# Weights, constant rows and clears of later stages placed in the first projection, with another step order in both projections

## The chip, the cores and the metric

The kernel runs on one core of a Trainium2 chip, as one launch. The metric is device time in microseconds (us). A core has TensorE (PE, matmuls and transposes, with its weight loads as PEld), VectorE (DVE), ScalarE (ACT), GpSimd (POOL) and SyncE (SP), each with its own instruction stream; here SP does nothing but issue DMAs, and ACT and POOL can issue some as well. They meet by semaphores.

## The reference

Two transformer layers follow each other on 8192 rows of 256 values (x is 8 x 1024 x 256, float32): attention A, a routed feed-forward layer, attention B, and the same feed-forward layer again. Each adds its result to its input and begins with a layernorm of it.

```
# attention A: 16 heads of 16, 4 key and value heads, relative positions
q = (x @ Wq.T) * 0.25;  k = x @ Wk.T (repeated for 4 heads);  v = x @ Wv.T (same)
bias[b,h,q,k] = q[b,h,q] . E[clip(k - q, -127, 127) + 127]
x = x + softmax(q.k + bias) @ v @ Wo.T
# feed-forward: 32 experts, capacity C = 320 rows each, top 1
probs = softmax(x @ w_router); top1, gate; pos = running count within the expert
buf = zeros((32*C + 1, 256)).at[slot].set(x)          # rows past C are dropped
y = (silu(buf @ w_gate) * (buf @ w_up)) @ w_down
x = x + where(accepted, y[slot] * gate, 0)
# attention B: 16 heads of 16, biases on q, k, v and o
q = (x @ wq.T + bq) * 0.25;  k = x @ wk.T + bk;  v = x @ wv.T + bv
x = x + softmax(q.k) @ v @ wo.T + bo
```

## The kernel before

The program is a row of blocks, and at the end of a block all engines meet. Its order: a block that turns the weights of A (`load_transposed`: load, transpose on PE, copy to SBUF), `project` for A, `relative_parts`, `attend` A, `after_attention` A (the output projection, the router and the dispatch), `experts`, then the same for B with `project` taking in the combine of the first feed-forward layer, and a last `combine`.

**project** goes over 16 chunks of 512 rows. Of a chunk c, DVE takes the mean and variance and ACT the root (`root`), DVE writes the normed rows `xn` (`norm`), PE turns them (`turn`, 8 transposes into `pT`), ACT copies them to `xT` (`copy`), and PE multiplies by three weights: V (`pV`, 8 matmuls), q and k (`pR`). DVE adds the bias column into `full` and writes V out (`split`). ACT rounds `full` to the upper of two float32r halves (`first_parts`), POOL subtracts it for the lower half, and SP stores both (`q_parts`, `ka_parts` or `kb_parts`). The helper `chunks` takes a list of (lead, step) for each engine and writes, for every chunk c, the steps with chunk c + lead in the order of the list. In the first projection SP also clears `expert_in`, 10,240 rows of 1 KB, and the left edge of `relative_rows`. In the second projection POOL gathers the feed-forward rows (`gather`, indirect DMAs) and DVE adds them to the residual X (`combine_chunk`), two chunks ahead.

**attend** has 64 units of 16 windows. A window has two scoring passes (`pE`) of two halves each, so 4 exps on ACT of 128x512 (`exp(0)` to `exp(3)`, into `probs`), the sums over values on PE (`pO`) and the row maxima of later units (`pM` on PE, `nm` on DVE), from which SP makes rows of the query tile by way of DRAM. For B a window is two half-windows of 2 score matmuls, 2 maxima matmuls and 8 value matmuls. At the end of a unit ACT copies `pO` to `osb` (`copy_out`) and SP stores it. The helper `windows` takes (lead, period, step) and writes each step at window g where g + lead is a multiple of the period, in the order of the list. After each body of 16 units SP loads the sums, DVE inverts them, and SP stores the inverse (`load_sums`, `invert`, `store_inverse`). The tiles `qs` and `ks` have constant rows (0 and 1), set by DVE in a block of its own before each `attend`. In B, POOL adds the output bias `bo` to X (16 adds) while attention begins.

**after_attention** first turns its weight Wo in a block of its own, then goes over 16 chunks; its SP loads are `osl` (from `attended`) and `den` (from `reciprocals`).

Of the kernel before, what the change touches and what calls it, by code (L numbers as in the profile page):

```python
# [162 lines left out]
def project(nc, kind, x_dram, X, w, Q, K, V, ident, clear=None, tail=None):  # L163
# [11 lines left out]
                   " v_ready bias_row bias_mm bias_col ones passed scaled combined", x_in=2, parts_out=4, v_out=2)  # L175
    with ExitStack() as ctx:
# [30 lines left out]
        pV = psum("pV", [P, CT, nv])  # L207


        with nc.Block() as block:  # L210
            @block.sync
            def _(sp):
                if A:
                    sp.dma_start(brow[0:1, 0, 0:HD], w["E"][0:1, :]).then_inc(s["bias_in"], 16)
                    sp.dma_start(brow[0:1, 1, 0:HD], w["E"][NREL - 1:NREL, :]).then_inc(s["bias_in"], 16)
                else:
                    sp.dma_start(brow[0:1, 0, :], w["bq"].rearrange("(a n) -> a n", a=1)).then_inc(s["bias_in"], 16)
                    sp.dma_start(brow[0:1, 1, :], w["bk"].rearrange("(a n) -> a n", a=1)).then_inc(s["bias_in"], 16)
                    sp.dma_start(bv[:, :], w["bv"].rearrange("(a n) -> a n", a=1).broadcast_to([P, nv])).then_inc(s["w_in"], 16)
                    sp.wait_ge(s["w_in"], 16)  # L220

            @block.vector
            def _(dve):
                nc.vector.memset(one[:, :], 1.0)
                nc.vector.memset(vs[:, :, :, :, :, :], 1.0).then_inc(s["ones"], 1)
                dve.wait_ge(s["bias_in"], 32)
                for k in range(2 if A else 4):
                    if A:
                        dst = bprm[0:1, k, 0:nk].rearrange("o (a d j) -> o a d j", a=2, d=HD)
                        src = brow[0:1, k, 0:HD].unsqueeze(1).unsqueeze(3).broadcast_to([1, 2, HD, 2])  # L230
                    else:
                        dst = bprm[0:1, k, :].rearrange("o (d h) -> o d h", d=HD)
                        src = brow[0:1, k // 2, (k % 2) * P:(k % 2 + 1) * P].rearrange("o (h d) -> o d h", d=HD)

                    last = nc.vector.tensor_scalar(dst, src, 1.0 if A or k > 1 else 0.25, None, ALU.mult)
                last.then_inc(s["bias_row"], 1)
                dve.wait_ge(s["bias_mm"], 1)
                rows = nk if A else P
                nc.vector.tensor_copy(bcol[0:rows, 0:2 if A else 4], pT[0:rows, 0, 0:2 if A else 4]).then_inc(s["bias_col"], 1)

            @block.tensor
            def _(pe):
                pe.wait_ge(s["bias_row"], 1)
                rows = nk if A else P
                for k in range(2 if A else 4):
                    last = nc.tensor.matmul(pT[0:rows, 0, k:k + 1], bprm[0:1, k, 0:rows], one[0:1, 0:1],
                                            start=True, stop=True)
                last.then_inc(s["bias_mm"], 1)
# [1217 lines left out]
```

## Time and profile before

| | us |
|---|---|
| median of 3 runs | 4859.62 (4859.52 to 4865.02) |
| the profiled execution | 4851.05 |
| its span, first to last instruction | 4849.3 |

The profiled execution's span is divided by the stages as follows, from the starts of their first instructions in the trace. The mean granted clock of TensorE is 0.94 of full speed.

| stage | from | to |
|---|---|---|
| weights of A, bias block | 2 | 12.6 |
| project A (16 chunks) | 12.6 | 225.6 |
| relative_parts, constant rows | 225.6 | 259.0 |
| attend A | 259.0 | 2142.5 |
| Wo block, after_attention A, experts | 2142.5 | 2612.0 |
| weights of B, bias block | 2612.0 | 2630.3 |
| project B (16 chunks) | 2630.3 | 2866.1 |
| constant rows | 2866.1 | 2886.6 |
| attend B | 2886.6 | 4283.4 |
| Wo block, after_attention B, experts, combine | 4283.4 | 4849.3 |

How to read the rows: a busy time of an engine sums its instructions in a stretch; in the timeline a row is one instruction or a run of like ones, with what the engine waited for in brackets. A wait is put down to the last semaphore that came.

### The profile page before, as it was taken

How to read it: one execution, taken by the hardware profiler on the slowest of the kernel's cores; microseconds unless marked ns; L12 is line 12 of the kernel's file. 1: busy time of each engine (PE TensorE's matmuls, PEld its weight loads, DVE VectorE, ACT ScalarE, POOL GpSimd, SP SyncE). 2: the span in 40 equal slices, each digit the busy share in tenths (PEclk: the TensorE clock that was granted, in tenths of full speed). 3: DMA queues.
4: the chain of work that ended last, by engine and by line, in shares of the span. 5: the costliest groups of instructions: out<-in, count | busy, mean ns of one | idle time of the engine just before them, and what ended most of it. 6: DMA issues, size and time to landing. Idle time of an engine off the chain costs nothing. (4 is left out here: it accounts for less than half of the span.)

```text
span 4849.3 us, 86388 instructions
## 1 busy us (share of the span) xinstructions
PE 4284.8 (88%) x30186; PEld 2269.7 (47%) x30186; DVE 3417.9 (70%) x7327; ACT 2918.7 (60%) x5516; POOL 1412.3 (29%) x1694
## 2 busy tenths in 40 slices
PE   7679999999999999968797859999999999965991
PEld 4345555555555555537464533333333333345661
DVE  5477777777777777737123869999999999935223
ACT  2247777777777777746111216888888888844110
POOL 3334444444444444416101851000000000016005
PEclk9769999999999999988898978999999999987996
DMA  6678888888888888836453762222222222233654
GB/s 207 213 234 261 263 269 253 263 261 267 264 260 263 271 252 260 260 104 206 148 178 117 275 197 53 69 63 65 69 67 67 63 65 69 51 116 105 182 177 153
DMA packets 589469, 846.55 MB, mean 175 GB/s; under 512 B 67896, under 2 KB 467248, under 8 KB 589081
## 3 DMA queue, kind: packets, MB, share of 16 engines
q1 hardware_dynamic: 576792, 808.74, 54.9%
q0 software_dynamic: 12288, 32.80, 2.2%
q8 instruction: 223, 3.65, 0.3%
q14 instruction: 166, 1.35, 0.1%
HBM read 466.57 MB, written 375.41 MB: 174 GB/s over the span
## 5 line engine op out<-in xcount | busy, mean ns | idle before, releaser
L893 ACT ACTIVATE Aa_probs<-Aa_pE 128x512 f32<-128x512 f32 x2048 | 1120.8, 605 | 446.3 <-PE Aa_pE L714 400.8
L818 DVE TENSOR_REDUCE Ba_nm<-Ba_pM 128x1 f32<-128x1024 f32 x1024 | 1236.1, 1221 | 88.9 <-PE Ba_pM L737 80.7
L893 ACT ACTIVATE Ba_probs<-Ba_pE 128x512 f32<-128x512 f32 x2048 | 1119.7, 595 | 195.2 <-PE Ba_pE L691 67.1
L821 DVE TENSOR_REDUCE Aa_mpart<-Aa_pM 128x1 f32<-128x512 f32 x1024 | 704.0, 688 | 384.1 <-PE Aa_pM L749 372.4
L749 PE MATMUL Aa_pM<-Aa_ks,Aa_qs 62*128 62x512 f32 (+3 forms) x2688 | 839.9, 397 | 5.6 <-DVE Aa_mpart L828 2.2
L737 PE MATMUL Ba_pM<-Ba_ks,Ba_qs 62*128 62x512 f32 x2048 | 757.9, 451 | 47.7 <-DMA Ba_ks<-kb_parts 44.0
L691 PE MATMUL Ba_pE<-Ba_qs,Ba_ks 64*128 64x512 f32 x2048 | 747.4, 444 | 0.0
L777 PE MATMUL Ba_pO<-Ba_probs,Ba_vals 128*32 128x256 f32 x8192 | 655.0, 391 | 60.2 <-ACT Ba_osb L914 59.8
L699 PE MATMUL Aa_pE<-Aa_qs,Aa_ks 64*128 64x512 f32 (+3 forms) x2048 | 648.2, 376 | 4.5 <-DMA Aa_qs<-maxima 2.8
L699 PEld LDWEIGHTS Aa_pE<-Aa_qs,Aa_ks 64*128 64x128 f32 x2048 | 336.2, 184 | 509.3 <-ACT Aa_probs L893 493.5
L777 PE MATMUL Aa_pO<-Aa_probs,Aa_vals 128*32 128x512 f32 x4096 | 545.8, 605 | 9.6 <-ACT Aa_probs L893 6.9
L875 POOL TENSOR_TENSOR Aa_near<-Aa_near,Aa_nm 128x1152 f32<-128x1152 f32 x256 | 539.2, 2106 | 0.0
L828 DVE CUSTOM_DVE_ANT_0 Aa_near<-Aa_pM,Aa_bias 128x384 f32<-128x384 f32 (+1 forms) x1024 | 525.2, 513 | 7.3 <-DMA Aa_bias<-relative_rows 7.3
L691 PEld LDWEIGHTS Ba_pE<-Ba_qs,Ba_ks 64*128 64x128 f32 x2048 | 307.2, 185 | 411.5 <-ACT Ba_probs L893 369.4
L714 PE MATMUL Aa_pE<-identF,Aa_near 128*128 128x128 f32 x2816 | 449.3, 286 | 0.0
L749 PEld LDWEIGHTS Aa_pM<-Aa_ks,Aa_qs 62*128 62x128 f32 x2688 | 431.6, 188 | 28.3 <-DVE Aa_mpart L821 10.0
L1116 POOL IOTA Bo_eint<- 128x32 int32 x1 | 0.2, 154 | 1361.6 <-POOLq L63 1361.6
L861 POOL COPY Aa_relsb<-Aa_relsb 128x256 f32<-128x256 f32 x512 | 195.4, 400 | 645.4 <-ACT Aa_relsb L901 645.1
L714 PEld LDWEIGHTS Aa_pE<-identF,Aa_near 128*128 128x128 f32 x2816 | 297.3, 141 | 167.3 <-issue 157.2
L777 PEld LDWEIGHTS Ba_pO<-Ba_probs,Ba_vals 128*32 128x32 f32 x8192 | 162.2, 108 | 428.8 <-ACT Ba_probs L893 302.7
L901 ACT COPY Aa_relsb<-Aa_pE 128x508 f32<-128x508 f32 x512 | 302.9, 592 | 82.8 <-PE Aa_pE L762 62.6
L737 PEld LDWEIGHTS Ba_pM<-Ba_ks,Ba_qs 62*128 62x128 f32 x2048 | 311.6, 188 | 65.7 <-issue 45.7
(247 smaller groups left out, 5032.0 us busy)
## 6 DMA issues: line engine op xcount, KB each, us to landing
Aa_bias<-relative_rows SPq DMA_DIRECT2D x512, 384.0 KB, 5.7
relative_rows<-Aa_relsb SPq DMA_DIRECT2D x512, 382.0 KB, 5.4
Aa_qs<-q_parts SPq DMA_DIRECT2D x384, 64.0 KB, 3.6
Aa_ks<-ka_parts SPq DMA_DIRECT2D x192, 128.0 KB, 5.9
Ba_qs<-q_parts SPq DMA_DIRECT2D x384, 64.0 KB, 2.3
Ba_ks<-kb_parts SPq DMA_DIRECT2D x192, 128.0 KB, 4.4
q_parts<-Ap_parts SPq DMA_DIRECT2D x32, 512.0 KB, 2.8
attended<-Aa_osb SPq DMA_DIRECT2D x64, 256.0 KB, 6.5
```

What stands on the lines that cost most here:

```text
L691: nc.tensor.matmul(out, keys[:, h // 2, w * P:(w + 1) * P], qs[row:row + K2M, u % BODY, h // 2, :], start=True, stop=True).then_inc(s["pe_ ...
L699: last = nc.tensor.matmul(out[:, cols], keys[:, v, w * P:(w + 1) * P], qs[row:row + K2M, u % BODY, h // 2, cols], start=True, stop=True)
L714: last = nc.tensor.transpose(pE[:, at_ring["s", g, n] % RING, b * P:(b + 1) * P], near[:, u % BANDS, HEADS[n], b, (r + 1) * P:(r + 2) * P] ...
L737: last = nc.tensor.matmul(out, query, keys[:, h // 2, half * HALF:(half + 1) * HALF], start=True, stop=True)
L749: last = nc.tensor.matmul(out[:, (c % 4) * P:(c % 4 + m) * P], query, keys[:, v, first * P:(first + m) * P], start=True, stop=True)
L777: last = nc.tensor.matmul(pO[h * VW:(h + 1) * VW, queries], vals[:, jj, w, 0 if A else h, :], probs[:, g % 2, h, queries], start=(w == 0 a ...
L818: nc.vector.reduce_max(nm[:, u % 2, at:at + 1], both, AX.X, negate=True).then_inc(s["max_free"], 1)
L821: nc.vector.reduce_max(mpart[:, u % 2, at, 0:1], first, AX.X).then_inc(s["max_free"], 1)
L828: nc.vector.tensor_tensor_reduce(out=near[:, u % BANDS, h, qb, lo:lo + len(blocks) * P], in0=second[:, far:HALF], in1=bias[:, r % BIASES, ...
L875: last = nc.gpsimd.tensor_tensor(three, three, m[:, rest].unsqueeze(2).broadcast_to([P, 3, 3 * P]), ALU.add)
L893: nc.scalar.activation(probs[:, g % 2, HEADS[n], :], pE[:, at_ring["s", g, n] % RING, :], ACT.Exp).then_inc(s["pe_free"], 1)
L901: nc.scalar.copy(relsb[:, g % 4, :, 0:NREL2], pE[:, at_ring["r", g] % RING, 0:2 * NREL2] .rearrange("p (q c) -> p q c", q=2)).then_inc(s[" ...
```

## The change

1. The block of bias columns is no longer a block of its own: its steps stand at the head of the projection's block, in both projections.
2. Project A loads five later weights (Wo of A, wq, wk, wv, wo of B; 256 KB each) and the table E, by DMAs that ACT issues. PE turns them in 10 slabs of two transposes, plus E, and ACT copies them to tiles that live to the end, all ahead of ACT's first root. DVE makes the relative parts in the first `split`, and SP places them after the chunks. POOL sets the constant rows of `qs` and `ks` once, which now live through both attentions. The blocks that did this before are gone: the weights of B, both Wo blocks, `relative_parts`, and the constant rows ahead of each `attend`.
3. In both projections PE's order becomes V, q, turn of the next chunk, k, and ACT's: root, round q, copy of the next chunk, round k.
4. The clears of `expert_in` move from project A to SP's queue in attend A, one of 16 every 32 windows, from a 1 KB row of zeros that is read many times.
5. ACT issues the first keys of each attention at the block's start, and SP skips them.
6. In attend B `copy_out` moves from behind the first exp of a unit's second window to behind the third exp of its first window. In A it stays.
7. The last body's sums, inverse and store move from the end of `attend` into `after_attention`, where the loads of chunk 14 on wait for them; the router weight is loaded behind the first chunks' loads.
8. In attend B POOL's adds of `bo` wait for the first `ms` (the value that the first query rows are made of).

```diff
-        with nc.Block() as block:
-            @block.sync
...
+        pw = psum("pw", [P, 2, 4, P]) if A else None
+        slabs = [(k, a) for k in range(len(later)) for a in range(2)] if A else []
...
-                    rows = buf.rearrange("(b h p r) d -> b h p (r d)", b=B, h=2, p=P)
-                    sp.dma_start(rows[b, half], zeros[:, 0:rows.shape[3]]).then_inc(zeroed, 16)
...
+                if A:
+                    sp.wait_ge(s["e_low"], 1)
+                    for p in range(2):
+                        for at, part in enumerate((0, 1, 0)):
+                            row = 64 * p + at * HD
+                            sp.dma_start(rel[row:row + HD, :].bitcast(F32),
+                                         eparts[:, part, :].bitcast(F32)).then_inc(s["e_placed"], 16)
...
                 def split(c, half, b):
+                    if isinstance(c, int) and c == 0:
+                        dve.wait_ge(s["bias_col"], 1)
+                        if A:
+                            relative_parts()
...
-                chunks(act, [(1, root), (0, first_parts), (1, copy)])
+                if A:
+                    for k, (weight, _, _) in enumerate(later):
+                        act.dma_start(raws[k][:, :, :], weight.rearrange("(a p) d -> p a d", p=P)).then_inc(s["raw_in"], 16)
...
+                    for n, (k, a) in enumerate(slabs):
+                        _, to, view = later[k]
+                        act.wait_ge(s["raw_turned"], n + 1)
+                        for half in range(2):
+                            dst, src = view(to[:, half, a * P:(a + 1) * P], pw[:, n % 2, half, :])
+                            last = nc.scalar.copy(dst, src)
+                        last.then_inc(s["raw_copied"], 1)
...
+                chunks(act, [(1, root), (0, first_parts(0, 2)), (1, copy), (0, first_parts(2, M))])
...
                 if A:
+                    nc.gpsimd.memset(ks[:, :, :, :].bitcast(F32), 1.0)
+                    nc.gpsimd.memset(qs[:, :, :, :].bitcast(F32), 0.0).then_inc(s["preset"], 1)
...
-                chunks(pe, [(0, multiply), (1, turn)])
+                bias_turns(pe)
+                if A:
+                    pe.wait_ge(s["raw_in"], 16 * (len(later) + 2))
+                    for n, (k, a) in enumerate(slabs):
+                        wait(pe, s["raw_copied"], n - 1)
+                        for half in range(2):
+                            last = nc.tensor.transpose(pw[:, n % 2, half, :], raws[k][:, a, half * P:(half + 1) * P], ident[:, :])
+                        last.then_inc(s["raw_turned"], 1)
...
+                chunks(pe, [(0, multiply), (0, products_of(0, 2)), (1, turn), (0, products_of(2, len(products)))])
...
-        with nc.Block() as block:
-            @block.vector
-            def _(dve):
-                for half in (32, 96):
-                    nc.vector.memset(ks[half:half + 32, :, :, :].bitcast(F32), 1.0)
-                    nc.vector.memset(qs[half:half + 32, :, :, :].bitcast(F32), 0.0)
...
+                def clear_rows(g):
+                    zeros, zeroed, buf = clear
+                    part = g // (UNITS * WIN // (2 * B))
+                    sp.dma_start(buf.rearrange("(b p r) d -> b p r d", b=2 * B, p=P)[part],
+                                 zeros[:, 0:D].unsqueeze(1).broadcast_to([P, E * CAP // (2 * B * P), D])).then_inc(zeroed, 16)
...
                     pool.wait_ge(s["bias_row"], 16)
+                    pool.wait_ge(s["ms_ready"], 1)
...
-                        + [(0, 1, exp(0))] + ([] if A else [(-WIN - 1, WIN, copy_out)]) + [(0, 1, exp(1))]
-                        + ([(-WIN, WIN, copy_out)] if A else [])
-                        + [(0, 1, exp(2)), (0, 1, exp(3)), (LEAD_TURN, WIN, copy_max)])
+                        + [(0, 1, exp(0)), (0, 1, exp(1))]
+                        + ([(-WIN, WIN, copy_out), (0, 1, exp(2))] if A else [(0, 1, exp(2)), (-WIN, WIN, copy_out)])
+                        + [(0, 1, exp(3)), (LEAD_TURN, WIN, copy_max)])
...
-        woT = sb("woT", [P, 2, D])
-        load_transposed(nc, f"{kind}o", [(w["o"], woT, as_is)], identF)
...
                     b, half = divmod(c, 2)
+                    if b == B - 1 and half == 0:
+                        sp.wait_ge(s["rd_out"], 16)
```

The first place is PE at the head of project A and its first chunks (`pw` holds the turned later weights, `raw` and `eraw` the loaded ones, `bprm` the bias rows). Before:

```order
L246 MATMUL Ap_pT<-Ap_one,Ap_bprm 64x1 x2
L210 UNCONDITIONAL_BRANCH
L399 UNCONDITIONAL_BRANCH
L406 MATMUL Ap_pT<-identF,Ap_xn 128x128 x8
L415 MATMUL Ap_pV<-Ap_wvT,Ap_xT 128x64 x8
L421 MATMUL Ap_pR<-Ap_xT,Ap_wqT 128x512 x4
L421 MATMUL Ap_pR<-Ap_xT,Ap_wkT 64x512 x2
L406 MATMUL Ap_pT<-identF,Ap_xn 128x128 x8
```

And after the change:

```order
L253 MATMUL Ap_pT<-Ap_one,Ap_bprm 64x1 x2
L492 MATMUL Ap_pw<-identF,Ap_raw 128x128 x20
L496 MATMUL Ap_pw<-identF,Ap_eraw 16x128
L497 MATMUL Ap_pw<-identF,Ap_eraw 16x127
L461 MATMUL Ap_pT<-identF,Ap_xn 128x128 x8
L470 MATMUL Ap_pV<-Ap_wvT,Ap_xT 128x64 x8
L481 MATMUL Ap_pR<-Ap_xT,Ap_wqT 128x512 x4
L461 MATMUL Ap_pT<-identF,Ap_xn 128x128 x8
L481 MATMUL Ap_pR<-Ap_xT,Ap_wkT 64x512 x2
```

22 transposes stand ahead of the first chunk's turn, and in each chunk the turn of the next has moved ahead of the two k matmuls.

The second place is ACT at the same point: its DMAs, the copies of the slabs, the root (`rstd`), and the first chunk. Before:

```order
L361 ACT_TABLE_LOAD
L361 ACTIVATE Ap_rstd<-Ap_rstd 128x4
L366 COPY Ap_xT<-Ap_pT 128x1024
L361 ACTIVATE Ap_rstd<-Ap_rstd 128x4
L372 CAST Ap_parts<-Ap_full 128x512 x2
L372 CAST Ap_parts<-Ap_full 64x512 x2
L366 COPY Ap_xT<-Ap_pT 128x1024
```

And after the change, from the last of its DMAs:

```order
L413 DMA Ap_eraw<-in_L_attn_a_E_dram 127x16
L419 ACT_TABLE_LOAD
L419 COPY woTA<-Ap_pw 128x128 x4
L419 COPY wqTB<-Ap_pw 128x128 x4
L419 COPY wkTB<-Ap_pw 128x128 x4
L419 COPY wvTB<-Ap_pw 128x128 x4
L419 COPY woTB<-Ap_pw 128x128 x4
L423 COPY Ap_eT<-Ap_pw 16x255
L393 ACT_TABLE_LOAD
L393 ACTIVATE Ap_rstd<-Ap_rstd 128x4
L398 COPY Ap_xT<-Ap_pT 128x1024
L393 ACTIVATE Ap_rstd<-Ap_rstd 128x4
```

The first root now stands behind 21 copies and a second table load; in the chunks the copy of `xT` has moved between the roundings of q and k.

The third place is ACT in attend B from one unit to the next: the exps into `probs`, the copy of `pO` into `osb` and, once a unit, the rounding of the maxima (`mT`). Before, four rows make a unit:

```order
L914 COPY Ba_osb<-Ba_pO 128x512
L893 ACTIVATE Ba_probs<-Ba_pE 128x512 x11
L908 CAST Ba_mT<-Ba_pE 32x128
L893 ACTIVATE Ba_probs<-Ba_pE 128x512 x21
L914 COPY Ba_osb<-Ba_pO 128x512
```

And after the change:

```order
L963 COPY Ba_osb<-Ba_pO 128x512
L942 ACTIVATE Ba_probs<-Ba_pE 128x512 x13
L957 CAST Ba_mT<-Ba_pE 32x128
L942 ACTIVATE Ba_probs<-Ba_pE 128x512 x19
L963 COPY Ba_osb<-Ba_pO 128x512
```

The copy has moved ahead of two exps; nothing else in the unit's order has.

## Rows read from the trace of the kernel before

**Rows 1.** Windows by stage: stretch, length, busy us (instructions) by engine, clock, DMA share, GB/s.
```profile
core 0: us, PE busy (x) PEld busy (x) DVE busy (x) ACT busy (x) POOL busy (x), PEclk, DMA share, GB/s
70.00:155.00 85.00, 72.29 (x220) 41.65 (x219) 45.89 (x139) 21.28 (x36) 30.14 (x24) 0.74 0.74 235
155.00:206.00 51.00, 40.50 (x177) 22.01 (x175) 32.22 (x92) 17.57 (x29) 25.09 (x20) 1.00 0.86 276
317.00:2133.00 1816.00, 1804.17 (x12678) 952.40 (x12677) 1398.53 (x4256) 1365.29 (x2666) 844.10 (x991) 1.00 0.83 254
2934.00:4274.00 1340.00, 1279.85 (x12361) 486.75 (x12359) 1228.80 (x1140) 1153.22 (x2174) 0.00 (x0) 1.00 0.25 63
```

**Rows 2.** Timeline at the start of project A: start, us, engine, line, operation.
```profile
12.58 7.92 SPq L276 DMA_DIRECT2D Ap_xin<-in_L_attn_a_x_dram  x3
12.59 1.28 ACT L361 ACT_TABLE_LOAD   x1 [12.59 <-PEq L210]
18.27 0.20 ACT L361 ACTIVATE Ap_rstd<-Ap_rstd 128x4 f32<-128x4 f32 x1 [4.40 <-DVE Ap_rstd L153]
```

**Rows 3.** Timeline from the weights of B to project B's first gather.
```profile
2612.04 0.38 SPq L100 DMA_DIRECT2D B_raw<-in_L_attn_b_wq_dram  x1
...
2618.74 0.91 DVE L123 COPY Bp_wkT<-B_w_pt 128x128 f32<-128x128 f32 x4 [0.36 <-PE B_w_pt L110]
...
2630.27 1.05 POOL L388 DMA_INDIRECT Bp_yt<-expert_out,gidx  x1 [302.00 <-POOLq L210]
```

**Rows 4.** The tile pV of project A: instructions, ns min/median/max, first and last start.
```profile
L415 PE MATMUL Ap_pV<-Ap_wvT,Ap_xT x256: 275/275/476, 23.2 to 206.1; 128*128 128x64 f32 x128
```

**Rows 5.** Timeline of one chunk of project A at full clock, PE and DVE.
```profile
172.98 2.00 PE L415 MATMUL Ap_pV<-Ap_wvT,Ap_xT 128*128 128x64 f32 x16 [2.12 <-ACT Ap_xT L366]
...
178.40 1.93 PE L421 MATMUL Ap_pR<-Ap_xT,Ap_wkT 128*64 128x512 f32 x4
...
180.26 1.09 PE L406 MATMUL Ap_pT<-identF,Ap_xn 128*128 128x128 f32 x8
180.46 1.40 DVE L351 TENSOR_SCALAR Ap_full<-Ap_pR,Ap_bcol 64x512 f32<-64x512 f32 x2 [1.17 <-PE Ap_pR L421]
...
183.47 2.00 PE L415 MATMUL Ap_pV<-Ap_wvT,Ap_xT 128*128 128x64 f32 x16 [2.12 <-ACT Ap_xT L366]
...
185.00 1.38 DVE L158 TENSOR_SCALAR Ap_xn<-Ap_xin,Ap_mv,Ap_rstd 128x256 f32<-128x256 f32 x4
```

**Rows 6.** Timeline between project A and attend A, SP's queue.
```profile
225.64 0.36 SPq L479 DMA_DIRECT2D e_raw<-in_L_attn_a_E_dram  x1
...
258.96 2.68 SPq L594 DMA_DIRECT2D Aa_qs<-q_parts  x6
```

**Rows 7.** Timeline from attend A to after_attention A, SP's queue.
```profile
2133.20 0.33 SPq L651 DMA_DIRECT2D attended<-Aa_osb  x1
...
2147.80 0.64 SPq L991 DMA_DIRECT2D Ao_osl<-attended  x1
```

**Rows 8.** The tile pV of project B: instructions, ns min/median/max, first and last start.
```profile
L415 PE MATMUL Bp_pV<-Bp_wvT,Bp_xT x256: 379/379/793, 2647.1 to 2847.0; 128*128 128x256 f32 x128
```

**Rows 9.** Timeline in one chunk of project B: the turn on PE, the combine's add on DVE.
```profile
2763.15 1.04 PE L406 MATMUL Bp_pT<-identF,Bp_xn 128*128 128x128 f32 x8
...
2766.09 1.96 DVE L325 TENSOR_TENSOR X<-X,Bp_yt 128x1024 f32 x1 [0.24 <-DVE Bp_yt L321]
```

**Rows 10.** Timeline from the constant rows of B into attend B.
```profile
2866.11 5.18 DVE L561 MEMSET Ba_ks<- 32x6144 f32 x1 [11.06 <-issue]
...
2886.60 0.36 SPq L668 DMA_DIRECT2D Ba_bo<-in_L_attn_b_bo_dram  x1
2889.90 36.89 POOL L882 TENSOR_TENSOR X<-X,Ba_bo 128x1024 f32<-128x1024 f32 x16 [32.87 <-DMA Ba_bo<-in_L_attn_b_bo_dram]
```

**Rows 11.** Waits in attend B, 2934 to 4275: us in total, times, longest.
```profile
PE Ba_pO L777 <- ACT Ba_osb L914: 59.8, 63, 1.0
```

**Rows 12.** Timeline at a unit's boundary in attend B, ACT and PE.
```profile
3419.04 0.58 ACT L914 COPY Ba_osb<-Ba_pO 128x512 f32<-128x512 f32 x1
...
3419.68 0.64 PE L777 MATMUL Ba_pO<-Ba_probs,Ba_vals 128*32 128x256 f32 x8 [0.93 <-ACT Ba_osb L914]
```

More of the change, by code:

```diff
@@ L160, in normalize_steps, with project @@
     last.then_inc(s["xn_ready"], 1)
-def project(nc, kind, x_dram, X, w, Q, K, V, ident, clear=None, tail=None):
+def project(nc, kind, x_dram, X, w, Q, K, V, ident, clear=None, tail=None, turned_w=None, ahead=None):
     A = kind == "A"
@@ L213, in _, with bias_columns @@
+        def bias_columns(dve):
+            nc.vector.memset(one[:, :], 1.0)
+            nc.vector.memset(vs[:, :, :, :, :, :], 1.0).then_inc(s["ones"], 1)
+            dve.wait_ge(s["bias_in"], 32)
+            for k in range(2 if A else 4):
                 if A:
-                    sp.dma_start(brow[0:1, 0, 0:HD], w["E"][0:1, :]).then_inc(s["bias_in"], 16)
-                    sp.dma_start(brow[0:1, 1, 0:HD], w["E"][NREL - 1:NREL, :]).then_inc(s["bias_in"], 16)
-                else:
[L217 to L220, printed above, removed]
@@ L222, in _ @@
-            @block.vector
-            def _(dve):
[L224 to L248, printed above, removed]
+                    dst = bprm[0:1, k, 0:nk].rearrange("o (a d j) -> o a d j", a=2, d=HD)
+                    src = brow[0:1, k, 0:HD].unsqueeze(1).unsqueeze(3).broadcast_to([1, 2, HD, 2])
+                else:
+                    dst = bprm[0:1, k, :].rearrange("o (d h) -> o d h", d=HD)
+                    src = brow[0:1, k // 2, (k % 2) * P:(k % 2 + 1) * P].rearrange("o (h d) -> o d h", d=HD)
@@ new lines, in bias_columns, with bias_turns @@
+                last = nc.vector.tensor_scalar(dst, src, 1.0 if A or k > 1 else 0.25, None, ALU.mult)
+            last.then_inc(s["bias_row"], 1)
+            dve.wait_ge(s["bias_mm"], 1)
+            rows = nk if A else P
+            nc.vector.tensor_copy(bcol[0:rows, 0:2 if A else 4], pT[0:rows, 0, 0:2 if A else 4]).then_inc(s["bias_col"], 1)
+        def bias_turns(pe):
+            pe.wait_ge(s["bias_row"], 1)
+            rows = nk if A else P
+            for k in range(2 if A else 4):
+                last = nc.tensor.matmul(pT[0:rows, 0, k:k + 1], bprm[0:1, k, 0:rows], one[0:1, 0:1],
+                                        start=True, stop=True)
+            last.then_inc(s["bias_mm"], 1)
@@ L928, in in_steps, with after_attention @@
                 step(k + ahead)
[L931 removed]
+def after_attention(nc, kind, x_dram, X, OV, RD, w, woT, identF, BUF, gate, gidx, sent, before):
     A = kind == "A"
```

215 lines of the change are left out of this document (129 added, 86 removed).

## Prediction

> **What bounds the kernel now.** I read the table of windows by stage first, to see which engine is full where. In attention A, TensorE is busy for 1804 of 1816 us at the full clock; in attention B for 1280 of 1340, with DVE at 1229 and ACT at 1153 close behind [rows 1]. There little is to be had except from a wait of PE. Project A is another matter: between 70 and 155 us the granted clock is 0.74, between 155 and 206 it is 1.00 with the same work [rows 1]. Then I read the timelines between the stages, since a block waits there for one chain while all other engines stand still. The reader is to see the start times: from the load of E to attention A's first query load 33.3 us pass [rows 6], from the last store of attention A to the first load behind it 14.6 [rows 7], from the load of B's weights to the first gather 18.2 [rows 3], from the constant rows to attention B 20.5 [rows 10]. The change works on these seams, and on the order within a chunk.
>
> **The change part by part.** Durations are those of the profiled execution, 4851.05 us (span 4849.3); the median is 8.6 above it, and I add that at the end.
>
> *Start of project A: +10.* ACT's first root stood at 18.27 [rows 2]. Now 1.31 MB of weights are loaded beside the first x (0.5 MB a chunk, three chunks issued at once [rows 2]). At the 276 GB/s of a full stretch [rows 1], 2.4 MB take 8.5 us; the loads start some 2 to 3 us earlier, as the bias block is gone, and I let them land at 20. Then come 10 slabs. In the turning of B's weights, four transposes with their copies follow each other in 0.91 + 0.36 = 1.27 us [rows 3], so a slab of two is 0.64 and ten are 6.4; E takes about 1, and the second table load 1.28 [rows 2]. The root comes at 28.7, +10. Low bound +4 (weights land at 17, some slabs beside them), high +16 (they land at 24 and ACT copies slower than DVE). POOL's constant rows (10,240 columns) lie beside this: by DVE's 5.18 us for 6144 columns [rows 10] they are 9 us, by POOL's own adds (36.89/16 per 1024 columns [rows 10]) 23; POOL's first work waits for the first products behind 33 us, so they cost nothing; uncovered they would be 9 to 23.
>
> *Chunks of project A: −43.* The V matmuls go from 23.2 to 206.1 as starts of records; the last record starts 1.7 behind its chunk's first, so the period is (206.1 − 1.7 − 23.2)/15 = 12.1 [rows 4]. At full clock it is 183.47 − 172.98 = 10.49, of which PE waits 2.12 for ACT's copy of the turned rows [rows 5]. The clock itself cost 85 − 220/(177/51) = 21.6 us in the slow stretch (220 matmul groups at the rate of the fast one [rows 1]). In the new order the k matmuls stand between the turn and V, 1.93 us [rows 5], and cover the copy. PE alone would then need 10.49 − 2.12 = 8.4. But a loop through DVE is longer: from the start of the k bias add to the end of the next norm 185.00 + 1.38 − 180.46 = 5.92, then a handover of 0.1, the turn of 1.09, the k matmuls of 1.93, and 0.13 until DVE starts on them (180.33 to 180.46) [rows 5]: 9.2. With the clock full, 15 × (12.1 − 9.2) = −43. With the clock as before, the 21.6 stay nearly whole: −23. I take the first, since the idle stretches of PE shrink from 2.1 us to pieces under one. The Trainium skill, page "TensorE: Matmul & The Clock Gate", section "HAM oscillation — how this bites in real kernels", says that pauses between bursts of matmuls bring the clock down to half, and that bursts without pauses keep it; by it the sum is the −43. By the row alone both are open, since 0.74 and 1.00 were granted to one and the same order.
>
> *Project A to attention A: −29.5.* The 33.3 us [rows 6] go. Six DMAs that place the relative parts stay, in SP's queue behind the chunks; six of the query loads issue in 2.68 [rows 6], and with their landing I put 3.8 back. DVE's three operations and the turn of E lie in the first chunk, where DVE has room. The first keys from ACT's queue and fewer waits ahead of them: −1 more (0 to −2).
>
> *Attention A: 0.* Its SP queue gets 16 clears, 10.5 MB beside 254 GB/s × 1816 us = 461 MB, at a DMA share of 0.83 [rows 1]; the cover is the sixth of the DMA time that is free. If none were hidden, 10.5 MB at 254 GB/s would be 41 us. I take 0, as PE idles for 12 us in the whole stretch, and no more.
>
> *End of attention A: −9; the same in B: −10.* 14.6 us lie between the last store and the first load [rows 7]: the sums' load, inverse and store, then the block that turns Wo. Now the first load waits for the last store's landing and the block's end alone, for which I let 5.6 and, in B with its shorter chain of 13.9, 3.9 remain. The sums and their inverse are needed by chunk 14 of 16 only, behind most of that stage's work; if that cover were gone, up to the 9 would come back, as a wait of chunk 14's load.
>
> *Start of project B: −17.5.* 18.2 us go [rows 3]; 0.7 remains for the block. The bias columns now lie beside the first gather's landing, about 7 us as well; if they were late, +3.
>
> *Chunks of project B: +4.5.* The period is (2847.0 − 3.3 − 2647.1)/15 = 13.1 [rows 8] (V's run lasts 3.7, its last record starts 3.3 behind). DVE sets it, not ACT's copy: the add of the combine takes 1.96 there [rows 9]. The loop from DVE's norm through PE back to DVE's bias add gets the turn and its handover inside where only the products were, and at most 1.04 a chunk [rows 9] is lost, 15.6; against it DVE's adds move to where POOL splits less. From −8 (they get that back and half as much) to +25 (the turn whole, and the clock below full for a third of it); I take 0.3 a chunk.
>
> *Project B to attention B: −19.5.* The 20.5 us of constant rows [rows 10] go, 1 us is added by the longer queue. In the fill, keys load beside queries, −2.3. POOL's 16 adds of bo (36.89 us [rows 10]) now start when the first query rows are made, beside the first 37 us of the loop. If DVE's maxima were slowed there by half, +18 at most; I take 0, as POOL's adds ran beside the first maxima before as well.
>
> *Loop of attention B: −18.* At a unit's boundary PE's first value matmuls wait 0.93 us for the copy of pO [rows 12], 59.8 us in 63 units [rows 11]. The copy (0.58 [rows 12]) must stand between exps in any place. What its later place cost is the rest: 0.93 − 0.58 = 0.35, of which I let 0.28 go, × 63 = −18. Bounds: all of 59.8 less a remnant, −45; and +5 if the exp pushed back by the copy makes PE wait for it as long.
>
> Sum: 10 − 43 − 29.5 − 1 − 9 − 10 − 17.5 + 4.5 − 19.5 − 2.3 − 18 = −135.3. From the profiled execution that gives 4716; on the median, **4724**.
>
> **The rivals.**
> *The clock of project A still alternates.* For it: half the stage ran at 0.74 though PE was busy 72 of 85 us [rows 1]. Against it: the wait that the change fills is the longest one of a chunk. It gives 4724 + 20 = 4744.
> *Project B gets a longer loop.* The copy that the order covers isn't what bounds B: its DVE loop does, and it gets longer by up to 1.04 a chunk, and PE's pause grows, so that its clock may fall too. Against it: DVE has slack beside PE in part of the chunk. +18, so 4742.
> *The clears slow attention A.* For it: DMA engines at 0.83, and 1 KB pieces. Against it: PE never waits long. +15 to +41: 4739 to 4765.
> *The new place of copy_out gains nothing*, as ACT is the tighter engine at the boundary: +18, so 4742.
> *The other side: attention B falls to the lower clock.* POOL's adds and ACT's copy now stand at other places, and a pause of PE there might take the clock to 0.5. A half-window is 1340/1024 = 1.31 us with 1.25 of PE [rows 1], and at half the clock would be up to 2.5, so 1.2 longer; from 135/1.2 = 112 of the 1024 on, the change is slower than before. Against it: that stretch is at 1.00 throughout, with pauses of 0.93 us in it.
>
> **How the numbers follow.** The forecast holds with 0.62 (its own range 4702 to 4744), A's clock 0.17, project B 0.10, the clears 0.05, copy_out 0.04, the other side 0.02. The bounds of the terms, mainly +16 and −8 of project B, +4 and +16 of the start, −45 of the loop, reach to 4694 below; above, two of the rivals together reach 4768. Within 0.2% (10 us) is about what a measurement of this kernel can't tell from no change; no case but a mix of several lies there, so 0.01; slower is the other side's 0.02, faster 0.97.
>
> **What would show it.** Right: first V of project A near 33 us, its period 9.2 and a granted clock of 1.00; one block from chunk 16 to attention A in under 10 us; no weights' block between experts and project B; a wait of PE for osb near 0.65 a unit in B; attention A's length unchanged at 64 units. Wrong: a granted clock of 0.7 to 0.8 in project A, a period over 14 in project B, idle PE behind DMA in attention A, or a wait of the first chunks of after_attention for the sums.

## The result and the profile after

The changed kernel takes 4733.57 us (median of 4 runs, 4732.28 to 4735.95) against 4859.57 before: a ratio of 0.9739 (95% interval 0.9723 to 0.9754), 126 us faster. The forecast was 4724, its range 4694 to 4768. The profiled executions differ by less, 4849.3 to 4734.2 us of span, 115.1: before was profiled in an execution 8.5 under its median, after in one 2.4 above its. The terms below are taken from the two profiles, by the start of the first and last instruction of a stage.

| stage | forecast | measured | from |
|---|---|---|---|
| start to the first V of project A | +10 | +8.8 | 23.2 to 32.0 |
| chunks of project A | −43 | −41.1 | 181.2 to 140.1 |
| last V of A to the first exp of attend A | −30.5 | −29.1 | 112.4 to 83.3 |
| loop of attend A | 0 | −0.4 | 1814.0 to 1813.6 |
| its last exp to the first load behind it | −9 | −9.1 | 17.0 to 7.9 |
| from there to the first V of project B | −17.5 | −13.1 | 499.3 to 486.2 |
| chunks of project B | +4.5 | +16.4 | 196.6 to 213.0 |
| last V of B to the first exp of attend B | −21.8 | −23.0 | 90.1 to 67.1 |
| loop of attend B | −18 | −14.5 | 1338.7 to 1324.2 |
| its last exp to the first load behind it | −10 | −9.0 | 16.3 to 7.3 |
| all behind | 0 | −1.0 | 560.5 to 559.5 |
| sum | −135.3 | −115.1 | |

The windows by stage of the changed kernel (columns as in [rows 1]):

```profile
32.00:70.00 38.00, 36.37 (x143) 20.65 (x144) 25.67 (x80) 11.50 (x21) 15.15 (x13) 0.90 0.63 184
70.00:155.00 85.00, 77.91 (x336) 41.99 (x335) 61.84 (x200) 32.68 (x57) 47.08 (x38) 1.00 0.93 273
255.00:2069.00 1814.00, 1803.40 (x12673) 953.14 (x12672) 1398.79 (x4258) 1364.49 (x2664) 844.48 (x993) 1.00 0.85 261
2563.00:2776.00 213.00, 180.24 (x600) 107.64 (x601) 169.32 (x356) 51.38 (x90) 145.65 (x110) 0.95 0.67 242
2843.00:4167.00 1324.00, 1282.45 (x12338) 488.19 (x12337) 1232.24 (x1140) 1153.32 (x2173) 25.78 (x12) 1.00 0.26 64
```

In the same 85 us of project A, 336 groups of matmuls are done instead of 220, and the clock is 1.00 instead of 0.74; in the first 38 us of the chunks it is 0.90. Attend A has two points more of DMA share and the same length. In project B PE is idle for 33 of 213 us and its clock is below full.

The two pV tiles (instructions, ns, first and last start), to be set beside [rows 4, 8]:

```profile
L470 PE MATMUL Ap_pV<-Ap_wvT,Ap_xT x256: 275/275/476, 32.0 to 173.8; 128*128 128x64 f32 x128
L470 PE MATMUL Bp_pV<-wvTB,Bp_xT x256: 379/379/792, 2563.1 to 2779.4; 128*128 128x256 f32 x128
```

By the same working as in the forecast the periods are 9.34 and 14.2 us; they were 12.1 and 13.1.

The timeline at the start of project A, and of one chunk at full clock:

```profile
19.29 5.46 PE L492 MATMUL Ap_pw<-identF,Ap_raw 128*128 128x128 f32 x20 [4.26 <-DMA Ap_eraw<-in_L_attn_a_E_dram]
25.66 1.28 ACT L393 ACT_TABLE_LOAD   x1
26.95 0.21 ACT L393 ACTIVATE Ap_rstd<-Ap_rstd 128x4 f32<-128x4 f32 x1
...
126.56 2.00 PE L470 MATMUL Ap_pV<-Ap_wvT,Ap_xT 128*128 128x64 f32 x16 [0.33 <-ACT Ap_xT L398]
128.03 1.40 DVE L146 BATCH_NORM_STATS2 Ap_stats<-Ap_xin 128x6 f32<-128x256 f32 x4 [0.27 <-DMA Ap_xin<-in_L_attn_a_x_dram]
132.34 1.09 PE L461 MATMUL Ap_pT<-identF,Ap_xn 128*128 128x128 f32 x8 [0.30 <-DVE Ap_xn L158]
135.63 2.00 PE L470 MATMUL Ap_pV<-Ap_wvT,Ap_xT 128*128 128x64 f32 x16 [0.33 <-ACT Ap_xT L398]
```

The weights have landed at 19.29 (20 was forecast), the 20 transposes take 5.46, the second table load stands right ahead of the root. In the chunk, PE's wait of 2.12 for the copy [rows 5] has become 0.33, and a chunk takes 135.63 − 126.56 = 9.07.

One chunk of project B, PE, DVE and POOL:

```profile
2691.16 3.62 PE L470 MATMUL Bp_pV<-wvTB,Bp_xT 128*128 128x256 f32 x16
2691.36 0.75 DVE L382 TENSOR_SCALAR Bp_full<-Bp_pR,Bp_bcol 128x512 f32<-128x512 f32 x1 [0.88 <-PE Bp_pR L481]
2692.02 2.31 DVE L346 TENSOR_TENSOR Bp_yt<-Bp_yt,gate 128x1024 f32<-128x1024 f32 x1
2694.58 1.96 DVE L350 TENSOR_TENSOR X<-X,Bp_yt 128x1024 f32 x1 [0.24 <-DVE Bp_yt L346]
2699.34 1.43 DVE L158 TENSOR_SCALAR Bp_xn<-X,Bp_mv,Bp_rstd 128x256 f32 x4
2700.83 1.09 PE L461 MATMUL Bp_pT<-identF,Bp_xn 128*128 128x128 f32 x8 [2.63 <-DVE Bp_xn L158]
2701.76 3.60 PE L481 MATMUL Bp_pR<-Bp_xT,wkTB 128*128 128x512 f32 x8
2705.40 0.75 DVE L382 TENSOR_SCALAR Bp_full<-Bp_pR,Bp_bcol 128x512 f32<-128x512 f32 x1 [0.88 <-PE Bp_pR L481]
```

Here is the loop: from one last bias add to the next, 2691.36 to 2705.40, every row behind the V matmuls starts when the one above it (or a small step left out) has ended: DVE's combine, statistics and norm until 2700.77, then the turn, then the k matmuls, 14.04 us. PE waits 2.63 for the normed rows, where before it waited 1.53 for ACT's copy.

### The profile page after: what moved, and what is told of

Its sections match the earlier page's. It is cut to its first block and busy times, and to the rows that moved or that the text cites. A ratio compares the mean times of both kernels' runs of the same rounds, so it can differ in the third digit from the quotient of the medians.

```text
span 4734.2 us, 86241 instructions
## 1 busy us (share of the span) xinstructions
PE 4272.2 (90%) x30186; PEld 2258.8 (48%) x30186; DVE 3376.5 (71%) x7298; ACT 2923.3 (62%) x5538; POOL 1418.5 (30%) x1696
## 5 line engine op out<-in xcount | busy, mean ns | idle before, releaser
L795 PE MATMUL Aa_pM<-attend_k,attend_q 62*128 62x512 f32 (+3 forms) x2688 | 838.3, 396 | 3.5 <-DVE Aa_mpart L874 2.0
L783 PE MATMUL Ba_pM<-attend_k,attend_q 62*128 62x512 f32 x2048 | 759.6, 452 | 26.8 <-DMA attend_q<-q_parts 23.0
L737 PE MATMUL Ba_pE<-attend_q,attend_k 64*128 64x512 f32 x2048 | 749.6, 445 | 0.0
L745 PE MATMUL Aa_pE<-attend_q,attend_k 64*128 64x512 f32 (+3 forms) x2048 | 649.0, 376 | 4.4 <-DMA attend_q<-maxima 2.7
L745 PEld LDWEIGHTS Aa_pE<-attend_q,attend_k 64*128 64x128 f32 x2048 | 336.6, 185 | 509.3 <-ACT Aa_probs L942 493.0
L737 PEld LDWEIGHTS Ba_pE<-attend_q,attend_k 64*128 64x128 f32 x2048 | 307.8, 185 | 412.4 <-ACT Ba_probs L942 370.4
L795 PEld LDWEIGHTS Aa_pM<-attend_k,attend_q 62*128 62x128 f32 x2688 | 431.8, 188 | 25.7 <-DVE Aa_mpart L867 9.7
L783 PEld LDWEIGHTS Ba_pM<-attend_k,attend_q 62*128 62x128 f32 x2048 | 312.1, 188 | 44.8 <-DMA attend_q<-q_parts 23.8
```

What stands on the lines that cost most here:

```text
L737: nc.tensor.matmul(out, keys[:, h // 2, w * P:(w + 1) * P], qs[row:row + K2M, u % BODY, h // 2, :], start=True, stop=True).then_inc(s["pe_ ...
L745: last = nc.tensor.matmul(out[:, cols], keys[:, v, w * P:(w + 1) * P], qs[row:row + K2M, u % BODY, h // 2, cols], start=True, stop=True)
L783: last = nc.tensor.matmul(out, query, keys[:, h // 2, half * HALF:(half + 1) * HALF], start=True, stop=True)
L795: last = nc.tensor.matmul(out[:, (c % 4) * P:(c % 4 + m) * P], query, keys[:, v, first * P:(first + m) * P], start=True, stop=True)
```

## The experiments

Each kernel is the changed one with one edit (run 12 has three); times are medians of 4 runs, ratios are to the kernel before, measured beside them. Differences are from the 4736.11 of run 1, which was measured together with runs 2 to 4; the kernel before had a median of 4852.5 there and of 4857 beside the later runs, so of the medians a difference of some 5 us shows nothing by itself.

**1. The changed kernel again.** 

> The changed kernel once more, as the measure for the others. If its profile is typical, project A has a period near 9.3 us at a granted clock of 0.97 and project B one near 14.2; time about 4734 us. If the two earlier profiles were only samples of a clock that comes and goes, one of the two periods differs by over 0.5 us.

4736.11 us, ratio to before 0.9759 (0.9743 to 0.9775); periods 9.31 and 14.15, each stage within 1.1 us of the first profile but the last one (2.5). The profile is typical. The granted clock of project A's chunks is 1.00 throughout here.

**2. Project B in the old order.**

```diff
-  chunks(pe, [(0, multiply), (0, products_of(0, 2)), (1, turn), (0, products_of(2, len(products)))])
+  chunks(pe, [(0, multiply), (0, products_of(0, len(products))), (1, turn)])       # in B; ACT alike
```

> Project B alone gets the old order (PE: V, q, k, turn; ACT: root, all roundings, copy), all else stays changed. Theory (the new order lengthens the loop through DVE in project B): its period goes from 14.2 back to 13.0, PE waits 1.5 us a chunk for the copy of xT again, and the kernel is 16 us faster, about 4717. Rival (project B lost through something else, such as the merged bias block or the clock): the period stays near 14.2 and the time within 4 us of 4734.

4724.90 us, 0.9736 (0.9717 to 0.9756). Period and wait, from the tile and the waits view (who waits for whom, us, times, longest):

```profile
L471 PE MATMUL Bp_pV<-wvTB,Bp_xT x256: 379/379/794, 2565.4 to 2766.1; 128*128 128x256 f32 x128
...
PE Bp_pV L471 <- ACT Bp_xT L398: 22.6, 15, 1.5
```

The stage is back to 197.4 us (13.16 a chunk), 14.8 less than in run 1, and the wait for the copy is back. The theory holds: the order costs project B these 15 us. The runs spread from 4717 to 4733, and the median shows 11 of them.

**3. The combine in one pass.** DVE's multiply and add become four fused instructions.

```diff
-  nc.vector.tensor_tensor(yt[:, half, :, :], yt[:, half, :, :], gate[...], ALU.mult)
-  nc.vector.tensor_tensor(rows, rows, yt[:, half, :, :], ALU.add)
+  for t in range(CT):
+      nc.vector.scalar_tensor_tensor(out=row, in0=yt[:, half, t, :], scalar=at, in1=row, op0=ALU.mult, op1=ALU.add)
```

> In project B DVE's two passes of the combine (multiply by the gate, 2.0 us; add to X, 2.0 us, with a handover of 0.24) become four fused instructions of one pass each, the form that the last stage has (485 ns for 128x256, so 1.9 us, or about 2.6 if POOL's work beside them slows them by a third). The order is the new one. Theory (the loop through DVE sets the period of 14.05): the loop shrinks by 1.9 to 2.6, so that PE's own 11.5 to 11.8 is reached or nearly so, 15 x 2.2 = 33 us faster, about 4701. Rival (the granted clock of 0.95 and PE's chain set it): under 5 us faster.

4726.16 us, 0.9735 (0.9718 to 0.9751), 10 us less; the stage takes 201.9, a chunk 13.46. The four instructions (timeline, beside POOL's subtractions):

```profile
2676.57 3.72 DVE L351 SCALAR_TENSOR_TENSOR X<-Bp_yt,gate,X 128x256 f32 x4
```

They take 0.93 each where the last stage has 485 ns. The loop shrank by 0.8 and the period by 0.7, so DVE's loop sets it; but the edit couldn't show much, since something doubles what DVE does there (run 6 shows what).

**4. Project A in the old order.** The edit of run 2, for A.

> Project A alone gets the old order, all else stays changed (the clears of expert_in are in attend A). Theory (the order gave the 41 us of project A, by covering the copy and by keeping the clock up): the period goes from 9.3 to 12.1, the clock to under 0.9, about 4774. Rival 1 (the order gave only the 2.1 us wait, and the clock's fall had to do with the clears beside it): period 10.5 at full clock, about 4752. Rival 2 (the moved clears gave it): within 5 us of 4734.

4792.69 us, 0.9870 (0.9853 to 0.9886), 57 us more, and more than any theory said. Project A's windows:

```profile
32.00:70.00 38.00, 33.49 (x100) 19.61 (x100) 19.36 (x58) 8.88 (x16) 11.32 (x9) 0.82 0.49 140
70.00:155.00 85.00, 69.63 (x261) 39.49 (x260) 53.12 (x157) 25.45 (x45) 36.41 (x29) 0.88 0.71 210
155.00:225.00 70.00, 57.93 (x186) 33.62 (x187) 37.19 (x110) 19.28 (x33) 27.60 (x22) 0.77 0.62 182
```

The clock is below full from end to end, the period 12.85, the stage 53.1 longer. So the clock falls without the clears beside it too (rival 1 falls), and the moved clears are not the gain (rival 2). The old order pauses PE each chunk and here pays for it a second time by the clock. It doesn't always: the kernel before, in the same order, had the full clock not only from 155 us on [rows 1] but also before the stretch at 0.74:

```profile
30.00:70.00 40.00, 31.71 (x141) 17.43 (x140) 27.43 (x82) 14.26 (x24) 20.10 (x16) 1.00 0.85 270
```

What decides between the two is not shown. The profile, at 4801.23 the slowest of the four runs, holds 12.9 us more in attend B, by a single stall (last section).

**5. The gate on ACT.** ACT multiplies by the gate behind its copy; DVE only adds.

```diff
+  last = nc.scalar.activation(yt[:, half, t, :], yt[:, half, t, :], ACT.Identity,
+                              scale=gate[:, c * CT + t:c * CT + t + 1])
```

> In project B ACT multiplies the gathered rows by the gate (four instructions of 128x256 in place of DVE's one pass), behind the copy of xT; DVE only adds. New order, ACT's steps written out per chunk. Theory (DVE's loop of 14.05 sets the period): it loses 2.31 + 0.24, so PE's 11.5 bounds, or up to 12 where ACT is late; 15 x 2.2 = 33 us faster than the changed kernel (4735), about 4702, with PE's wait for xn near 0.3 a chunk. Rival (POOL's subtractions slow whatever DVE does beside them, by as much in all): DVE's add grows and under 15 us are won.

4712.21 us, 0.9705 (0.9688 to 0.9722), 24 us less; the stage takes 191.3, a chunk 12.75.

```profile
2668.35 0.51 ACT L395 ACTIVATE Bp_yt<-Bp_yt,gate 128x256 f32<-128x256 f32 x1 [1.38 <-DMA Bp_yt<-expert_out,gidx]
...
2669.12 1.23 DVE L346 TENSOR_TENSOR X<-X,Bp_yt 128x1024 f32 x1 [2.19 <-ACT Bp_yt L395]
```

DVE's loop does set the period, but the edit put a new wait in it: ACT waits for the last gather, DVE for ACT, 2.19. And the add takes 1.23 here: POOL's next subtraction, which waits for ACT too, starts 0.33 behind it, at 2669.45.

**6. POOL's subtractions cut to 16 columns.** 

> In project B POOL subtracts only 16 of 512 columns of each lower half, and the others stay zero, so the queries and keys of attention B have less precision. Theory (POOL's subtractions, 6 us a chunk, double DVE's two-input instructions beside them): multiply and add of the combine fall from 2.0 to 1.23 us each, the period from 14.1 to 12.3, about 27 us faster, 4708. Rival (they take 2 us for another reason, such as the gathers that write the same tile): they stay at 2.0 and the period at 14.

4704.49 us, 0.9690 (0.9673 to 0.9707), 32 us less; a chunk takes 12.29. The groups by line of the combine (times, busy us, mean ns, idle before), the changed kernel first:

```profile
L346 DVE TENSOR_TENSOR Bp_yt<-Bp_yt,gate 128x1024 f32<-128x1024 f32 x14 | 28.2, 2013 | 0.0
L350 DVE TENSOR_TENSOR X<-X,Bp_yt 128x1024 f32 (+1 forms) x14 | 27.9, 1995 | 3.0 <-DVE Bp_yt L346 2.9
```

```profile
L350 DVE TENSOR_TENSOR X<-X,Bp_yt 128x1024 f32 (+1 forms) x15 | 18.4, 1225 | 3.0 <-DVE Bp_yt L346 2.9
L346 DVE TENSOR_TENSOR Bp_yt<-Bp_yt,gate 128x1024 f32<-128x1024 f32 x15 | 18.3, 1217 | 0.0
```

The gathers into the same tile are still there, so the rival falls: POOL's subtractions take these from 1.22 to 2.0 us. Without them the period is 1.86 shorter, 28 us of the stage; the two passes are 1.57 of it.

**7. The clears back in project A.**

```diff
+  sp.dma_start(rows[b, half], zeros[:, 0:rows.shape[3]]).then_inc(zeroed, 16)      # in clear_rows of project A
```

> The 16 clears of expert_in are back in project A's SP queue, as long rows from a zeros tile of 5 KB per partition; the new order stays. Theory (the DMA engines, 0.92 busy in project A's chunks now, have no room left): 10.5 MB at 270 GB/s are paid there, 20 to 38 us slower, about 4763, with DVE waiting for x; attend A stays at 1814. Rival (they fit in): within 5 us of 4735.

4745.33 us, 0.9772 (0.9754 to 0.9789). The window and the waits for x in project A, then the same wait in run 1:

```profile
70.00:155.00 85.00, 73.44 (x319) 40.16 (x320) 56.77 (x186) 30.90 (x53) 43.96 (x36) 1.00 1.00 320
...
DVE Ap_stats L146 <- DMA Ap_xin<-in_L_attn_a_x_dram: 14.9, 12, 2.0
```

```profile
DVE Ap_stats L146 <- DMA Ap_xin<-in_L_attn_a_x_dram: 5.1, 9, 1.2
```

The stage is 9.5 us longer and the DMA share 1.00: the engines are full. The rate rose to 320 GB/s, which the theory took as fixed at 270: of the 39 us that 10.5 MB take at that rate, 9.5 were paid. Attend A is the same without them (1813.4), so the move is worth some 10 us and costs nothing.

**8. copy_out back behind the first exp.**

```diff
-  [(0, 1, exp(0)), (0, 1, exp(1)), (0, 1, exp(2)), (-WIN, WIN, copy_out), (0, 1, exp(3))]
+  [(0, 1, exp(0)), (-WIN - 1, WIN, copy_out), (0, 1, exp(1)), (0, 1, exp(2)), (0, 1, exp(3))]
```

> copy_out of attend B is back behind the first exp of the second window, all else changed. Theory (its place gave the 14.5 us of the loop): the loop from first to last exp takes 1338.7 again, PE waits 0.93 us for osb in each unit, about 4749. Rival (the gain came from the adds of bo, the constant rows or the keys): within 4 us of 4735.

4751.66 us, 0.9787 (0.9770 to 0.9804), 16 us more. The waits in the loop, then those of the changed kernel:

```profile
PE Ba_pO L823 <- ACT Ba_osb L963: 59.8, 63, 1.0
```

```profile
PE Ba_pO L823 <- ACT Ba_probs L942: 40.0, 63, 0.6
```

The loop takes 1343.5, 19.3 more than after and 4.8 more than before. So the place of the copy is worth 19 to 20 us, 0.3 in each of 63 units, as in the two wait rows (59.8 − 40.0); the other 4.8 fit POOL's adds, which now lie in the loop (run 10).

**9. The first chunk ahead of the slabs.** On PE the slabs stand behind the first turn, on ACT behind the first copy.

```diff
-  chunks(pe, [(0, multiply), (0, products_of(0, 2)), (1, turn), (0, products_of(2, len(products)))])
+  chunks(pe, [(0, multiply), (0, products_of(0, 2)), (1, turn), (1, turn_slabs), (0, products_of(2, len(products)))])
```

> The 10 slabs and E stand behind the first chunk's turn on PE and behind its copy on ACT, instead of ahead of the first root. Theory (the start is late by work that stands in front of the first chunk: 5.5 us of transposes, 6 us of copies, a second table load): the first V comes at 28 instead of 32.5, about 4 us faster, 4731. Rival (the start is late since x lands behind the weights): first V within 1.5 us of 32.5.

4730.85 us, 0.9747 (0.9720 to 0.9774).

```profile
L489 PE MATMUL Ap_pV<-Ap_wvT,Ap_xT x256: 275/275/421, 28.6 to 169.5; 128*128 128x64 f32 x128
```

The first V comes at 28.6 and the last 4 us earlier: nearly half of the late start (23.2 to 32 or 33) is the work in front of the first chunk. The rest is the transposes themselves, which still stand ahead of the first V.

**10. The adds of bo one to a unit.**

```diff
-  pool.wait_ge(s["ms_ready"], 1)
   for t in range(0, NT, CT):
+      pool.wait_ge(s["ms_ready"], 1 + t // CT)
```

> In attend B POOL's 16 adds of bo are given one to a unit, each behind that unit's ms, so that none lies beside DVE's making of ms. Theory (POOL's adds held that small DVE operation up, by 2.3 us in the profile of the changed kernel and by 14.5 in one other): its longest instruction falls under 0.3 us, 2 us faster in the profile, and up to 12 in an execution that has the long one. Rival (16 units now have an add beside DVE's maxima, which slows them): loop of attend B longer than 1326.

4734.81 us, 0.9753 (0.9727 to 0.9779): no difference in the time. The tile ms here, after the change, and in run 4 (ns min/median/max):

```profile
L891 DVE TENSOR_TENSOR Ba_ms<-Ba_nm,Ba_ms x64: 174/175/177, 2835.2 to 4135.9; 128x16 fp32r<-128x16 f32 x64
```

```profile
L891 DVE TENSOR_TENSOR Ba_ms<-Ba_nm,Ba_ms x64: 174/175/2283, 2831.3 to 4135.8; 128x16 fp32r<-128x16 f32 x64
```

```profile
L891 DVE CAST Ba_ms<-Ba_nm x64: 174/175/14504, 2888.8 to 4205.4; 128x16 fp32r<-128x16 f32 x64
```

The long instruction is gone and the loop takes 1320.5, 3.7 less than after the change and 3.0 less than in run 1, near the 4.8 of run 8; against run 1 the other stages took 2.7 more, so that the span is the same.

**11. The gather earlier, the gate behind the root.**

```diff
-  chunks(pool, [(2, gather), (0, split)], loop=False)
+  gather(0, 0, 0)
+  chunks(pool, [(3, gather), (0, split)], loop=False)
+  chunks(act, [(1, root), (2, scale_rows), (0, first_parts(0, 2)), (1, copy), (0, first_parts(2, M))], loop=False)
```

> As the run with the gate on ACT, but the gathers go out three chunks ahead instead of two, and ACT's multiplying stands behind the root, where ACT is idle. Theory (there ACT and DVE waited 1.6 to 2.2 us a chunk for the last gather): the wait is gone, the period comes to PE's 11.5 to 11.8, 15 x 1.0 = 15 us faster than the 4712 there, about 4697. Rival (DVE's add now lies beside POOL's subtractions and takes 2.0 again): period 12.2, about 4704.

4700.92 us, 0.9684 (0.9657 to 0.9711).

```profile
L478 PE MATMUL Bp_pV<-wvTB,Bp_xT x256: 378/379/793, 2565.6 to 2746.8; 128*128 128x256 f32 x128
...
L346 DVE TENSOR_TENSOR X<-X,Bp_yt 128x1024 f32 (+1 forms) x15 | 31.7, 2113 | 0.3 <-ACT Bp_yt L395 0.3
```

The period is 11.86. Both were right in part: the wait for the gather is gone (0.3 in all), and the add beside POOL takes 2.11 again, but the loop is short enough that PE is busy for 172.8 of the stage's 178 us.

**12. Runs 9, 10 and 11 together.** 

> The last three edits together, on the changed kernel. If they are independent their gains add: 4 + 2 + 36, about 4693. If the earlier start only moves project A's first wait, 4697.

4689.20 us (4684.56 to 4692.29), 0.9655 (0.9628 to 0.9681) of before and the fastest here: 47 us less than run 1, where the single gains (5.3, 1.3 and 35.2) sum to 42. Its first V is at 27.5.

## Why the forecast held, and where it didn't

*The number.* 4724 against 4733.57 is closer than the working was: by the stages the forecast is −135.3 against −115.1, 20 too much. The medians of that session are 126 apart and not 115, and these 11 us, which the forecast didn't foresee, hide half of the miss; that is luck (last paragraph of this section).

*The bound and the seams.* The forecast rested on the waits between blocks, and these terms came within 2 us of it: both ends of attention, the way into attend A and B. No run puts one of these blocks back; that their leaving gave this is read from the two traces alone. Attend A, at the full clock with PE busy throughout, took the clears without a trace.

*Chunks of project A, −43 against −41.1.* The wait that the k matmuls cover went from 2.12 to 0.33, and the clock is 1.00 from 70 us on (0.90 ahead of that, and 1.00 there too in run 1). The rival of an alternating clock (0.17) fell; run 4 shows what stood behind it, as without the new order the clock is 0.82, 0.88 and 0.77. The forecast put nothing on the clears' leaving this stage; run 7 shows that with the clears left there some 10 of the 41 are missing. It also put the clock's cost at 21.6; in run 4 the old order costs 53.1, of which the difference of the periods at full clock, 15 × (10.49 − 9.07) = 21, is the smaller part; the other 32 go with the lower clock. The Trainium skill, "TensorE: Matmul & The Clock Gate", section "HAM oscillation — how this bites in real kernels", which says that pauses between bursts bring the clock to half, agrees with run 4 in its direction; its own case has waits for DMAs that are longer than the 2.12 us here.

*Chunks of project B, +4.5 against +16.4: the step that failed.* It was "DVE sets it, not ACT's copy". The kernel before, in one chunk and the next:

```profile
2750.36 0.75 DVE L351 TENSOR_SCALAR Bp_full<-Bp_pR,Bp_bcol 128x512 f32<-128x512 f32 x1 [0.52 <-PE Bp_pR L421]
2751.03 1.90 DVE L321 TENSOR_TENSOR Bp_yt<-Bp_yt,gate 128x1024 f32<-128x1024 f32 x1
...
2758.05 1.42 DVE L158 TENSOR_SCALAR Bp_xn<-X,Bp_mv,Bp_rstd 128x256 f32 x4
...
2764.14 0.62 ACT L372 CAST Bp_parts<-Bp_full 128x512 fp32r<-128x512 f32 x1 [0.70 <-DVE Bp_full L351]
2764.66 1.00 ACT L366 COPY Bp_xT<-Bp_pT 128x1024 f32<-128x1024 f32 x1
2765.72 3.72 PE L415 MATMUL Bp_pV<-Bp_wvT,Bp_xT 128*128 128x256 f32 x16 [1.53 <-ACT Bp_xT L366]
```

PE's V, q, k and turn and the wait for ACT's copy, which stands behind the last rounding, made the period; PE waited 1.53 us a chunk for the copy, and run 2, with that order, has the same wait and the same period. DVE had the normed rows ready at 2758.05 + 1.42 = 2759.47, 3.7 us ahead of the turn [rows 9]. The new order took that wait away and put the k matmuls (3.6) and the turn (1.09) into DVE's loop, which then was the longest, 14.04. The loop could be added up from rows of before, as it was for project A: from the last bias add to the end of the norm 2759.47 − 2750.36 = 9.11, the turn and the k matmuls 4.6 (2700.77 to 2705.40 after the change), 13.7 against the period of 13.1, so some +9. The rest is that the multiply takes 2.31 in the chunk shown and not 1.90: the forecast's second premise, that "DVE's adds move to where POOL splits less", failed too. On average the multiply went from 1.79 to 2.01 us, and run 6 shows that without POOL's subtractions it would be 1.22. The rival "project B gets a longer loop" (+18, given 0.10) comes nearest: the stage took 11.9 more than the forecast, by a longer loop and a lower clock (0.99 before, 0.95 after), though its premise that the copy didn't bound the stage before is wrong as well. The forecast had named a period over 14 in project B as a sign of being wrong, and 14.2 is what came.

*From attend A to project B, −13.1 against −17.5.* Of the 4.4 lost, 2.1 lie between the first gather and the first V (16.9 before, 19.0 after). The forecast hid the bias block behind the gather, but the block's constant fill on DVE now lies beside the gather's issue:

```profile
2544.22 3.47 DVE L233 MEMSET Bp_vs<- 128x4096 f32 x1 [0.84 <-issue]
2545.41 3.22 POOL L438 DMA_INDIRECT Bp_yt<-expert_out,gidx  x1 [0.30 <-issue]
...
2548.93 1.00 POOL L438 DMA_INDIRECT Bp_yt<-expert_out,gidx  x1 [0.30 <-issue]
```

The second issue takes 3.22 instead of 1.00 and ends 0.94 after the fill, as if it began anew there; it is so in every profile from the change on (2.74 in run 6), and before, where the fill was over when the gathers began, none of the 64 took over 1.82. The other 2.3 lie in after_attention and the experts. From the first load to the first V the profiles after and of runs 1, 2, 4 and 7 to 10, whose edits don't touch that stretch, have 486.2 to 488.6: it varies by as much, so that with one profile of before the 2.3 can't be told from that.

*Loop of attend B, −18 against −14.5.* The copy's place gave 19 to 20, by run 8, as worked out (0.28 to 0.35 a unit); the wait that is left, 40.0 in 63 units, is 0.63 where 0.65 was forecast, but ends with ACT's exps and not with osb. What was put at 0 is the adds of bo in the loop: 4 to 5, by runs 8 and 10. The cover named for them ("POOL's adds ran beside the first maxima before as well") was of the fill, ahead of the loop, and there too one instruction of ms took 2.26. That wait, now in the loop, is some 2.5 of the 4 to 5; the rest is not shown.

*The start, +10 against +8.8*, went step by step as written, but that its 2.4 MB hold two chunks of x and not three: the third load waits for the first normed rows. The opposite case, a lower clock in attend B, didn't come: 1.00 throughout.

*The median moved by 11 us more than the profiles.* That holds for the session of the forecast alone: beside run 1 the medians are 4852.5 and 4736.1, 116 apart, as the profiles are. The kernel before lies between 4845 and 4870 in all its runs, the changed one between 4732 and 4739. The mean granted clock of an execution was taken in each run: for the kernel before it goes from 0.936 in the run of 4870 to 0.941 in that of 4845, and 0.005 of 4850 us is 24 us, as much as the times differ by. So the spread goes with the clock; that it comes from project A would fit (run 4, in the same order, spreads from 4787 to 4801), but by stages only one execution of before is known, and that stays open.

## What to carry to other kernels

When steps of a software pipeline are reordered, add up each circle through the engines anew, the one that was not the bound above all: the same order that removed a wait of 2.1 us in one projection made a loop of 14.0 where 13.0 had been enough in the other. Work that moves to a quiet engine is not free for its neighbour: ask which other engine's instructions lie beside it. Seams between blocks, where all engines meet, were the surest gains here: their price could be read off two start times.
